# Integer cross attention: scores over 128 rows beside zeroed rows, with one half issued twice, and the exponentials' biases made by GpSimd

## The diff under test

All score products but those of the first tile are taken over 128 rows instead of 64. For that the tile's transposed queries are written twice, by two DMA transposes, and in each copy the rows of the other head of the pair are overwritten with zeros by a DMA; the sources of the zeros and the copies lie in memory that held the integer keys. The first half of the scores is issued twice. The bias is made by GpSimd, which runs up to four steps ahead with it of its conversion of bytes, and no longer by VectorE. The product with the projection, and what follows it, comes two steps later.

```diff
--- before.py
+++ after.py
@@ -1514,6 +1514,7 @@
 
     p_t_d = [signal(f"probabilities_t_by_dma{i}", 16) for i in range(6)]
     q_t_d = [signal(f"queries_t_by_dma{i}", 16) for i in range(2)]
+    zeroed_d = signal("other_rows_zeroed_by_dma", 16)
     k_t_d = [signal(f"keys_t_by_dma{i}", 16) for i in range(H // 2)]
     LN255 = math.log(255.0)
 
@@ -1526,7 +1527,10 @@
         mx, ls, rl = wk.take(NT * H), wk.take(NT * H), [wk.take(H) for _ in range(2)]
         c = Cut(arena_a)
         kt = [c.take(NT * P, BF16) for _ in range(H // 2)]
-        qt_ = [c.take(H // 2 * P, BF16) for _ in range(2)]
+        qt_ = c.take(H // 2 * P, BF16)
+        cz = Cut(big_b)
+        beside_zeros = [[cz.take(H // 2 * P, BF16) for _ in range(2)] for _ in range(2)]
+        zeros = cz.take(H // 2 * P, BF16)
         ca = Cut(arena_a, c.at)
         nf = l1x_nf
         kr = [ca.take(512) for _ in range(NB)]
@@ -1604,18 +1608,23 @@
                     z = 2 * k + c
                     turns(t, id_b, [(banks[z].h[:, i * P:(i + 1) * P], vq[:, value_keys(k * 2048 + c * 512, i)]) for i in range(4)]).then_inc(*ts.up(s, "vi", z))
             yield MEET
-            for n in range(N + 14):
+            for n in range(N + 16):
                 if n < N:
                     i, h = at(n)
                     r = slice(64 * (h % 2), 64 * (h % 2) + 64)
                     if h == 0:
-                        t.wait_ge(*(yield q_t_d[i % 2], s, i))
+                        t.wait_ge(*(yield (zeroed_d, s, i) if i else (q_t_d[0], s, 0)))
                     if i == 0 and h % 2 == 0:
                         t.wait_ge(*(yield k_t_d[h // 2], s))
                     if n >= 3:
                         t.wait_ge(*(yield exped, s, n - 3))
+                    if i == 0:
+                        q_, k_ = qt_[r, h // 2 * P:(h // 2 + 1) * P], kt[h // 2][r, :]
+                    else:
+                        q_, k_ = beside_zeros[i % 2][h % 2][:, h // 2 * P:(h // 2 + 1) * P], kt[h // 2]
+                        products(t, wide[n % 3][:, 0:512], [(q_, k_[:, 0:512])])
                     for c in range(2):
-                        ins = products(t, wide[n % 3][:, c * 512:(c + 1) * 512], [(qt_[i % 2][r, h // 2 * P:(h // 2 + 1) * P], kt[h // 2][r, c * 512:(c + 1) * 512])])
+                        ins = products(t, wide[n % 3][:, c * 512:(c + 1) * 512], [(q_, k_[:, c * 512:(c + 1) * 512])])
                     ins.then_inc(*scored.up(s, n))
                 if 0 <= n - 7 < N:
                     u = n - 7
@@ -1630,12 +1639,12 @@
                 if (i := ended_at(n - 10)) is not None:
                     t.wait_ge(*(yield normed_o, s, i))
                     turns(t, id_f, [(out_bank(i)[:, D + j * P:D + (j + 1) * P], oc[i % 2][:, j * P:(j + 1) * P]) for j in range(KH)]).then_inc(*o_in_psum.up(s, i))
-                if (i := ended_at(n - 12)) is not None:
+                if (i := ended_at(n - 14)) is not None:
                     t.wait_ge(*(yield o_t_a, s, i))
                     if i == 0:
                         t.wait_ge(*(yield as_, s, "weights"))
                     products(t, out_bank(i)[:, 0:D], [(ot[i % 2][:, j * P:(j + 1) * P], wp[j]) for j in range(KH)]).then_inc(*out_made.up(s, i))
-                if (b := batch_ended_at(n - 19)) is not None:
+                if (b := batch_ended_at(n - 21)) is not None:
                     yield from norm_tensor("l1f", big_a, odd_bank, [b], by_scalar=True)
                 if n in (128, 132):
                     yield from some(items_tensor, 1)
@@ -1677,13 +1686,11 @@
                 yield from whole_queries(b)
             v.tensor_scalar(nsq, sq, -1.0, None, ALU.mult).then_inc(*vs.up())
             yield MEET
-            for n in range(N + 14):
+            for n in range(N + 16):
                 if n < N:
                     z = n
                     v.wait_ge(*(yield scored, s, n))
-                    v.tensor_reduce(mx[:, z:z + 1], wide[n % 3], AX.X, ALU.max).then_inc(*vs.up())
-                    v.wait_ge(*vs.now())
-                    v.tensor_scalar(mx[:, z:z + 1], mx[:, z:z + 1], nsq[:, z:z + 1], LN255, ALU.mult, ALU.add).then_inc(*neg_max.up(s, n))
+                    v.tensor_reduce(mx[:, z:z + 1], wide[n % 3], AX.X, ALU.max).then_inc(*vs.up(s, "max", n))
                 if (i := ended_at(n - 8)) is not None:
                     v.wait_ge(*(yield exped, s, n - 8))
                     v.reciprocal(rl[i % 2], ls[:, i * H:(i + 1) * H]).then_inc(*vs.up())
@@ -1692,7 +1699,7 @@
                     if i >= 2:
                         v.wait_ge(*(yield o_in_psum, s, i - 2))
                     v.tensor_tensor(heads(oc[i % 2]), heads(out_bank(i)[:, 0:D]), each(rl[i % 2]), ALU.mult).then_inc(*normed_o.up(s, i))
-                if (i := ended_at(n - 13)) is not None:
+                if (i := ended_at(n - 15)) is not None:
                     v.wait_ge(*(yield gs, s, "bias", i))
                     v.wait_ge(*(yield out_made, s, i))
                     x_i = x[:, i * D:(i + 1) * D]
@@ -1735,11 +1742,11 @@
                 a.activation(wp[k], wp[k], ACT.Identity, scale=sv[:, k:k + 1]).then_inc(*as_.up(s, "weights"))
             yield MEET
             for n in range(N + 11):
-                if (b := batch_ended_at(n - 17)) is not None:
+                if (b := batch_ended_at(n - 19)) is not None:
 
                     a.wait_ge(*(yield q_t_d[b % 2], s, b))
                     yield from norm_scalar("l1f", big_a, None, [b], both=True)
-                if (b := batch_ended_at(n - 20)) is not None:
+                if (b := batch_ended_at(n - 22)) is not None:
                     yield from turned_scalar("l1f", b, odd_bank)
                 if n < N:
                     a.wait_ge(*(yield neg_max, s, n))
@@ -1778,9 +1785,22 @@
             yield from second_rest(2)
             yield from second_rest(3)
             yield MEET
+            for pr in range(4, 6):
+                g.wait_ge(*(yield k_t_d[pr], s))
+            g.memset(zeros, 0.0).then_inc(*gs.up(s, "zeros"))
             for b in range(1, NB):
                 yield from spread(b)
-            for n in range(N):
+            AHEAD = 4
+
+            def bias_of(n):
+                g.wait_ge(*(yield vs, s, "max", n))
+                g.tensor_scalar(mx[:, n:n + 1], mx[:, n:n + 1], nsq[:, n:n + 1], LN255, ALU.mult, ALU.add).then_inc(*neg_max.up(s, n))
+
+            for n in range(-AHEAD, N):
+                if n + AHEAD < N:
+                    yield from bias_of(n + AHEAD)
+                if n < 0:
+                    continue
                 g.wait_ge(*(yield p_t_d[n % 6], s, n))
                 if n >= 6:
                     g.wait_ge(*(yield mixed, s, n - 6))
@@ -1789,12 +1809,20 @@
                 if n % H == 4:
                     x_i = x[:, n // H * D:(n // H + 1) * D]
                     g.tensor_tensor(x_i, x_i, W["bp4"], ALU.add).then_inc(*gs.up(s, "bias", n // H))
-                if (b := batch_ended_at(n - 8)) is not None:
+                if (b := batch_ended_at(n - 10)) is not None:
                     yield from norm_gpsimd("l1f", [b])
             yield from ffn_gpsimd()
 
         def turn_queries(i):
-            sp.dma_start(qt_[i % 2].rearrange("p (r q) -> p r q", r=H // 2), qx[:, i * 1024:(i + 1) * 1024], transpose=True).then_inc(*q_t_d[i % 2].up(s, i))
+            for to in beside_zeros[i % 2] if i else [qt_]:
+                sp.dma_start(to.rearrange("p (r q) -> p r q", r=H // 2), qx[:, i * 1024:(i + 1) * 1024], transpose=True).then_inc(*q_t_d[i % 2].up(s, i))
+
+        def zero_other_rows(i):
+            sp.wait_ge(*(yield gs, s, "zeros"))
+            sp.wait_ge(*(yield q_t_d[i % 2], s, i))
+            for e, to in enumerate(beside_zeros[i % 2]):
+                other = slice(64 * (1 - e), 64 * (2 - e))
+                sp.dma_start(to[other, :], zeros[other, :]).then_inc(*zeroed_d.up(s, i))
 
         def turn_keys(pr):
             sp.dma_start(kt[pr].rearrange("p (i c) -> p i c", i=NT), kx[:, pr * 1024:(pr + 1) * 1024], transpose=True).then_inc(*k_t_d[pr].up(s))
@@ -1812,11 +1840,16 @@
                 turn_keys(pr)
             for n in range(N):
                 i, h = at(n)
-                if h == 4 and i + 1 < NT:
+                if h == (2 if i else 4) and i + 1 < NT:
                     sp.wait_ge(*(yield gs, s, "spread", (i + 1) // TB))
                     if i:
                         sp.wait_ge(*(yield scored, s, i * H - 1))
+                    else:
+                        for pr in range(4):
+                            sp.wait_ge(*(yield k_t_d[pr], s))
                     turn_queries(i + 1)
+                if h == 8 and i + 1 < NT:
+                    yield from zero_other_rows(i + 1)
                 sp.wait_ge(*(yield exped, s, n))
                 if n >= 6:
                     sp.wait_ge(*(yield gs, s, "whole", n - 6))
```

## What the kernel has to compute

```python
q = (x @ Wq + bq).reshape(1, B * N, H, hd)
kv = (cond @ Wkv + bkv).reshape(1, -1, 2, H, hd)
k, v = (kv[:, :, 0], kv[:, :, 1])
q = jnp.transpose(q * scale, (0, 2, 1, 3))
...
q = _fq_sym(q, axis=-1)
k = _fq_sym(k, axis=-1)
v = _fq_sym(v, axis=2)
attn = jnp.einsum('bhqd,bhkd->bhqk', q, k)
attn = jax.nn.softmax(attn.astype(jnp.float32), axis=-1)
attn = _fq_unsigned(attn, axis=-1)
out = jnp.einsum('bhqk,bhkd->bhqd', attn, v)
out = jnp.transpose(out, (0, 2, 1, 3)).reshape(B, N, C)
return out @ Wp + bp
```

## Where the time went without the edit

| | us |
|---|---|
| median of three runs | 1649.91 |
| profiled execution's own time | 1643.9 |
| its span | 1642.6 |
| TensorE busy in the span | 1428.1 |
| VectorE busy | 1096.7 |
| ScalarE busy | 796.2 |
| GpSimd busy | 752.1 |

### One profiled run, no edit

How to read it: one execution, slowest core, us unless ns; L and a number is a source line. 1 busy time by engine, 2 the same in 40 slices (tenths; PEclk the granted TensorE clock), 3 DMA queues, 4 the chain that set the end, 5 groups by cost and what they waited for, 6 DMA issues and landing times. The chain is left out here.

```text
span 1642.6 us, 25782 instructions
## 1 busy us (share of the span) xinstructions
PE 1428.1 (87%) x8360; PEld 1030.2 (63%) x8360; DVE 1096.7 (67%) x2831; ACT 796.2 (48%) x2003; POOL 752.1 (46%) x1214
## 2 busy tenths in 40 slices
PE   6999997889999988999999698556888777789999
PEld 4666764578888852333377587434666555568887
DVE  6877776357677669889845735675866588954222
ACT  3444442143434358788721624456777477741111
POOL 3888882056656646766712122434656423320000
PEclk9999997899999995555599899769999989999999
DMA  7000002100000016555450000020423264310000
GB/s 274 26 8 8 1 1 77 45 15 7 1 8 1 1 27 116 92 98 85 89 197 1 0 1 0 4 109 15 64 53 60 45 154 108 61 14 1 7 7 13
DMA packets 168836, 77.87 MB, mean 47 GB/s; under 512 B 156928, under 2 KB 161408, under 8 KB 167552
## 3 DMA queue, kind: packets, MB, share of 16 engines
q1 hardware_dynamic: 168704, 76.23, 19.9%
HBM read 37.40 MB, written 1.05 MB: 23 GB/s over the span
## 5 line engine op out<-in xcount | busy, mean ns | idle before, releaser
L101 PE MATMUL banks<-normed_t,arena_a 128*128 128x256 f32 x1120 | 257.3, 385 | 2.5 <-PEq L3667 2.5
L464 POOL TENSOR_TENSOR lut_weights<-lut_weights,arena_b 128x536 f32<-128x536 f32 x128 | 181.5, 1418 | 122.3 <-DVE arena_b L454 113.1
L101 PEld LDWEIGHTS banks<-normed_t,arena_a 128*128 128x128 f32 x1120 | 215.3, 193 | 33.0 <-issue 3.1
L596 POOL TENSOR_SCALAR work<-work,small 128x256 f32<-128x256 f32 (+1 forms) x384 | 175.1, 474 | 41.8 <-DVE small L588 41.8
L101 PE MATMUL banks<-arena_a 64*128 64x512 bf16 (+1 forms) x384 | 163.4, 545 | 16.4 <-ACT arena_a L1748 8.4
L1748 ACT ACTIVATE arena_a<-banks,work 128x1024 uint8<-128x1024 f32 x128 | 154.0, 1204 | 42.3 <-DVE work L1686 36.0
L1684 DVE TENSOR_REDUCE work<-banks 128x1 f32<-128x1024 f32 x128 | 155.4, 1214 | 19.5 <-PE banks L101 19.4
L1787 POOL TENSOR_SCALAR arena_a<-arena_a 128x1024 bf16<-128x1024 uint8 x128 | 132.3, 1045 | 55.0 <-DMA arena_a<-arena_a 54.8
L107 PE MATMUL banks<-identity,work 128*128 128x128 f32 x1000 | 139.1, 281 | 19.7 <-ACT work L541 6.2
L576 ACT ACTIVATE work<-banks,small 128x256 f32<-128x256 f32 (+1 forms) x258 | 114.8, 453 | 69.0 <-DVE small L563 55.4
L107 PEld LDWEIGHTS banks<-identity,work 128*128 128x128 f32 x1000 | 115.7, 144 | 41.9 <-issue 15.2
(11 more groups left out here) (467 smaller groups left out, 3187.7 us busy)
## 6 DMA issues: line engine op xcount, KB each, us to landing
arena_a<-in_L3f_wg SPq DMA_DIRECT2D x8, 512.0 KB, 3.9
arena_b<-in_lut_idx SPq DMA_DIRECT2D x8, 268.0 KB, 3.2
arena_b<-in_L_wqn SPq DMA_DIRECT2D x4, 512.0 KB, 10.2
arena_b<-in_L_wo SPq DMA_DIRECT2D x4, 512.0 KB, 13.0
arena_a<-in_L_wq SPq DMA_DIRECT2D x1, 2048.0 KB, 7.5
arena_a<-in_L_wo SPq DMA_DIRECT2D x1, 2048.0 KB, 12.5
arena_a<-arena_a SPq DMA_TRANSPOSE x128, 2.5
arena_b<-in_L2f_gv SPq DMA_DIRECT2D x1, 2048.0 KB, 7.9
```

The costliest lines, as they stand in the source:

```text
L101: ins = t.matmul(out, lhs_t, rhs, start=start and i == 0, stop=stop and i == n - 1)
L464: g.tensor_tensor(o, o, lut_t[j % 2], ALU.add).then_inc(*summed.up(c * LUT + j))
L596: ins = g.tensor_scalar(e[:, c], e[:, c], A.rl[n % 2][:, 2 * hh + i:2 * hh + i + 1], 0.0, ALU.mult, ALU.add)
```

## Timing with the edit

Change in run time: +1.6%.

The changed kernel takes 1671.13 us (median of four runs, 1665.62 to 1677.36), the kernel before beside it 1648.01 us: a ratio of 1.0159, with a 95% interval of 1.0125 to 1.0193. It is slower by 23 us, where 13 us less than the 1649.91 us measured first had been forecast.

What follows compares the result with a forecast made beforehand. TensorE at the low clock was taken to bound the integer cross attention; saving 0.10 x 112 = 11 us there and 2 us at the stage's end gave 1637 us, between 1622 and 1664.

Steps and rivals of the forecast that it cites:

- TensorE's clock would rise with scores of 128 rows and half of them issued twice: Integer cross attention: full-height scores, half as many again, bring TensorE's granted clock up from 0.50, its 1.2 GHz level.
- TensorE bounds the stage, so a fast TensorE is worth about 11 us, and 2 us more behind it: Integer cross attention, 1.62 us per head: low-clock TensorE bounds it; the change saves 0.10 x 112 = 11 us, plus 2.
- The 2 us behind the stage: End of the integer cross attention: 2 us saved because the fp32 work starts at the high clock.
- At the high clock ScalarE is the bound, at 1.40 us for an exponential with its row sum and 1.44 with copies: Integer cross attention: ScalarE bounds each head at 1.203 + 0.193 us per exponential, 1.44 us with its copies.
- GpSimd's biases and the DMA waits add 0.08 us per head over ScalarE: Integer cross attention: bias on GpSimd, 1.045 plus 0.2 us, and transpose waits add 0.08 us per head, 1.52 in all.
- The strongest way to slower was a clock that stays low: Integer cross attention: clock stays 0.50, TensorE's head takes 2.02 us, 45 us more, 1695 us; slower overall given 0.20.

## Afterwards

### Why the prediction was wrong

The forecast was 1637 us, 13 us faster; the change made the kernel 23 us slower, 1671.13 us against 1648.01. The main cause is that GpSimd now makes the exponentials' biases: with the biases alone put back on VectorE, all else of the change kept, the kernel took 1648.67 us, 22.5 us less, and was level with the kernel before (ratio 1.0016, 0.9992 to 1.0040). That it was level and not faster is the price of the added DMA work, which takes back what the rest of the change gains.

- **TensorE's clock would rise with scores of 128 rows and half of them issued twice.** Right. From 640 to 820 us the granted clock was 0.50, the 1.2 GHz level, although TensorE was busy for 166.6 of the 180 us; after the change it was 0.89, between dips. The first tile, which keeps 64 rows, stayed at 0.50 (623 to 640 us). With the biases on VectorE and the added DMA work gone it was 1.00 from 640 to 820 us; with the biases alone moved to GpSimd, scores of 64 rows kept, it stayed at 0.50. Which of the two, the rows or the repeated half, brings the clock up was not tried.

- **TensorE bounds the stage, so a fast TensorE is worth about 11 us, and 2 us more behind it.** The size came out right, by luck; the place was wrong. With the biases on VectorE, one DMA transpose of a tile's queries in place of two and no zeroing, the kernel took 1633.02 us, 12.6 us under the kernel before. But the 1.62 us that a head took on average was no step that TensorE set: in the middle of a tile the kernel before went on every 1.38 us, and this one every 1.37 to 1.38 with the clock at 1.00. That is VectorE's row maximum and bias, 1.21 and 0.21 us, one behind the other without a gap. TensorE, when it had work ready, went every 1.28 us there even at the low clock (its score products start at 738.68 and 739.96 us). The difference between 1.38 and 1.62 was made of waits at the ends of tiles, such as two exponentials 3.45 us apart around a projection of 2.08 us at the low clock. That is where the gain lies. A part of it can be due to the later place of the product with the projection, which was not tried apart. The 2 us behind the stage cannot be read: from the last exponential to the end of the profiled execution it was 814 to 823 us over the seven kernels.

- **At the high clock ScalarE is the bound, at 1.40 us for an exponential with its row sum and 1.44 with copies.** Wrong: the two durations were added, but they overlap. The read of the row sum starts 1.10 us after the exponential, and with its biases ready ScalarE went every 1.18 to 1.19 us in the kernel before. So the bias stood on VectorE, the engine that set the step in a tile's quiet middle, and taking it off that engine was the right aim: without it VectorE made three row maxima in 3.49 us at the entry of the changed kernel. No run shows what the stage would take with the bias on an engine with room for it.

- **GpSimd's biases and the DMA waits add 0.08 us per head over ScalarE.** This is the step that failed, a term of 0.08 x 112 = 9 us that measured 38 us: 1671.13 us against the 1633.02 us without both, 26.3 us for the biases and 11.8 for the DMA work. Three things were missed or sized too small.
  - *The step.* The bias was estimated at 0.2 us, and the sum of GpSimd's work was held to be under ScalarE's. It takes 0.267 us, and with 1.05 us for the conversion and two gaps of 0.08 and 0.09 us GpSimd needs 1.49 us per head. A lead of four heads hides a delay but no rate: ScalarE follows at 1.49 us instead of 1.38. Without the second transpose and the zeroing, the 128 exponentials took 208.0 us with the biases on GpSimd and 192.6 us with them on VectorE, 15.4 us apart. Some 90 of the steps are quiet ones of 1.49 us, which by an estimate is 90 x 0.11 = 10 of it; the rest lies at the ends of tiles, where a bias also waits behind GpSimd's part of the norm.
  - *The entry.* GpSimd works in program order, and the first bias stood behind a memset, which waits for the transposes of the keys and began 4.9 us after the first row maximum, and six operations of 6.06 us together that spread the integer queries. The first exponential came 12.3 us after the first row maximum instead of 1.6. With the first eight biases made by VectorE the kernel took 1659.75 us, 11 us less by the medians; its own trace gives 6 us net, as GpSimd is late all the same.
  - *The transposes.* The second transpose of a tile's queries and the two zeroings were named, but priced only within the same 0.08 us. Without them (the scores are then sums over two heads) the changed kernel took 1659.31 us, 11.8 us less; with the biases on VectorE they cost 15.7 us, about as much as what is left of the change gains. A transpose of bytes issued right behind two transposes of queries was used 4.0 us after its issue, against a usual 2.5 to its landing.

- **The strongest way to slower was a clock that stays low.** It did not happen. The slower result came by the engine that was held to have room, which a rival should have covered: GpSimd's 1.05 us of conversion had room in the average, but with the bias it stood both ahead of the exponentials and behind them.

The waits also took back part of the clock. This is the order of time of GpSimd, ScalarE and TensorE in the changed kernel, in a tile's quiet middle and at the end of a tile where GpSimd's norm chain stands ahead of a bias:

```profile
738.38 0.82 PE L101 MATMUL banks<-arena_a,big_b 128*128 128x512 bf16 x3 [0.48 <-ACT arena_a L1755]
...
756.94 0.19 POOL L346 TENSOR_SCALAR rstd<-mean_var 128x2 f32<-128x2 f32 x1 [0.77 <-DVE mean_var L1710]
757.22 0.71 POOL L348 TENSOR_TENSOR rstd<-rstd,minus_half 128x2 f32<-128x2 f32 x1
...
758.48 0.27 POOL L1797 TENSOR_SCALAR work<-work 128x1 f32<-128x1 f32 x1
758.78 1.21 ACT L1755 ACTIVATE arena_a<-banks,work 128x1024 uint8<-128x1024 f32 x1 [2.41 <-POOL work L1797]
...
760.13 1.46 PE L101 MATMUL banks<-arena_a,big_b 128*128 128x512 bf16 x3 [2.62 <-ACT arena_a L1755]
```

ScalarE waits 2.41 us for the bias, TensorE then 2.62 us for ScalarE, and the granted clock of 760 to 764.5 us is 0.50: the three score products take 1.46 us, where at the high level, at 738.38 us, they took 0.82. From 640 to 820 us the granted clock was 0.89 in the changed kernel, 0.92 with the biases on VectorE, 0.86 without the second transpose and the zeroing, and 1.00, with no such dip, with both.

### What to carry to other kernels

An average step is not the step: before a cost is put against a bound, read the quiet middle and the ends of a tile apart, because a faster engine gives back only the waits that it ends. Take an engine's own step from the starts of its instructions where nothing holds it back, not from a sum of durations, as these can overlap. When small work is moved to an engine in the middle of a chain, add up that engine's whole step with its gaps and compare it with the chain's quiet step, then look at what stands ahead of the first piece in program order. Transposes that share a queue with those on the path have a price of their own.

### What the runs showed of the hardware that had not been expected

TensorE was granted half its clock while it was busy for 166.59 of 180 us with 64-row scores and 16-column products, and the high clock in a kernel where it was busy for only 134.09 of 180 us: busy time alone does not tell the level.

In the changed kernel one, two and three score products of 512 columns took 0.61, 1.04 and 1.46 us at the low level (from 760.13 us), and 0.39, 0.61 and 0.82 us at the high one (from 738.38 us): each further product adds 0.42 to 0.43 us and 0.21 to 0.22 us. The Trainium skill's page "TensorE: Matmul & The Clock Gate" (Part 1, "Wait — 56ns, not 53.3ns?") gives 426.7 and 215.7 ns from start to start for such a product at 1.2 and 2.4 GHz, and the trace agrees.

An exponential over 128x1024 has a row of 1.19 to 1.20 us and the read of its row sum one of 0.19 us, yet the next exponential started 1.18 to 1.19 us after the last where ScalarE waited for nothing (747.28, 748.46 and 749.65 us in the kernel before).

A 128x1 multiply and add took 0.267 us on GpSimd and 0.214 us on VectorE, and each change from it to the conversion and back left a gap of 0.08 to 0.09 us.
